# Top-k attention heads: three of four counts of the widest row tile on VectorE, and eight heads per turn of the loop

**Trace summary.** The page is one execution under the profiler, slowest core; times in us unless marked ns, Lnnn a source line. Parts: engine busy times, 40 slices in busy tenths (PEclk is TensorE's granted clock), DMA queues, the critical chain, the costliest instruction groups (busy, mean ns, idle before and its releaser), DMA issues. The chain is left out here.

```text
span 7043.3 us, 119970 instructions
## 1 busy us (share of the span) xinstructions
PE 5284.9 (75%) x33440; PEld 3013.1 (43%) x33505; DVE 4499.3 (64%) x10239; ACT 3556.8 (50%) x6865; POOL 1685.2 (24%) x5169
## 2 busy tenths in 40 slices
PE   7896677967997689969554676666666764799878
PEld 4683565833443334436331333333333332344355
DVE  5334784355775677731586888888888875577531
ACT  2132221212664246632104999999999980266522
POOL 0303003030000000000003667666666660000000
PEclk9898887987998889979776777877878777799989
DMA  1331002324444254420021111111111102544310
GB/s 33 135 113 47 0 0 77 114 93 120 77 70 83 103 94 73 73 69 0 11 83 58 32 34 34 31 35 33 32 35 32 33 24 72 142 70 73 75 32 24
DMA packets 322193, 417.62 MB, mean 59 GB/s; under 512 B 61665, under 2 KB 208994, under 8 KB 321570
## 3 DMA queue, kind: packets, MB, share of 16 engines
q1 hardware_dynamic: 309282, 377.45, 22.6%
q0 software_dynamic: 12288, 33.57, 1.5%
HBM read 257.57 MB, written 152.04 MB: 58 GB/s over the span
## 5 line engine op out<-in xcount | busy, mean ns | idle before, releaser
L2204 ACT ACTIVATE attn_b_heads_signs<-attn_b_heads_scores,attn_b_heads_at_now 128x256 bf16<-128x256 f32 (+6 forms) x1792 | 1463.9, 818 | 68.1 <-POOLq L2345 32.5
L1736 ACT ACTIVATE ffn_heads_pt<-ffn_heads_sct 128x1024 f32<-128x1024 f32 (+3 forms) x768 | 588.7, 810 | 364.2 <-PE ffn_heads_sct L1667 280.4
L1789 DVE TENSOR_REDUCE ffn_heads_nmax<-ffn_heads_sc 128x1 f32<-128x512 f32 (+1 forms) x896 | 586.2, 688 | 162.5 <-PE ffn_heads_sc L1641 93.0
L2096 PE MATMUL attn_b_heads_sc<-attn_b_heads_ka,attn_b_heads_qa 96*128 96x512 bf16 (+3 forms) x768 | 319.1, 498 | 469.2 <-DVE attn_b_heads_scores L2383 371.8
L1638 PE MATMUL ffn_heads_sc<-ffn_heads_ks,ffn_heads_qs 96*128 96x512 bf16 (+3 forms) x1536 | 486.5, 346 | 71.7 <-DMA ffn_heads_v<-v_rows 57.8
L2438 DVE MAX8 attn_b_heads_below<-attn_b_heads_sc 128x8 f32<-128x256 f32 (+6 forms) x448 | 371.4, 833 | 119.5 <-issue 83.6
L2383 DVE TENSOR_SCALAR_CACHE_REDUCE attn_b_heads_scores<-attn_b_heads_sc 128x128 f32<-128x128 f32 (+7 forms) x512 | 373.3, 757 | 87.4 <-PE attn_b_heads_sc L2099 72.2
L1663 PE MATMUL ffn_heads_sct<-ffn_heads_qs,ffn_heads_ks 99*128 99x512 bf16 (+3 forms) x1536 | 411.9, 331 | 12.7 <-ACT ffn_heads_pt L1736 11.9
L2415 DVE TENSOR_SCALAR_CACHE_REDUCE attn_b_heads_above<-attn_b_heads_scores,attn_b_heads_below 128x256 bf16<-128x256 f32 (+6 forms) x448 | 363.2, 873 | 41.6 <-POOL attn_b_heads_below L2322 41.6
L1736 ACT ACTIVATE attn_a_heads_pt<-attn_a_heads_sct 128x1024 f32<-128x1024 f32 (+3 forms) x384 | 297.3, 812 | 175.6 <-PE attn_a_heads_sct L1667 135.8
L2222 ACT ACTIVATE attn_b_heads_pt<-attn_b_heads_sct 128x512 f32<-128x512 f32 x576 | 334.7, 591 | 88.6 <-PE attn_b_heads_sct L2150 87.5
(11 more groups left out here) (438 smaller groups left out, 12331.0 us busy)
## 6 DMA issues: line engine op xcount, KB each, us to landing
qk<-ffn_qkv_part SPq DMA_DIRECT2D x96, 256.0 KB, 2.2
ffn_heads_qs<-qk SPq DMA_DIRECT2D x192, 128.0 KB, 4.4
ffn_heads_ks<-qk SPq DMA_DIRECT2D x192, 128.0 KB, 7.0
ffn_xs<-rows_sorted SPq DMA_DIRECT2D x36, 512.0 KB, 4.2
products_sorted<-ffn_y SPq DMA_DIRECT2D x36, 512.0 KB, 3.2
v_rows<-ffn_qkv_vt SPq DMA_DIRECT2D x8, 2048.0 KB, 8.0
ffn_heads_v<-v_rows SPq DMA_DIRECT2D x32, 512.0 KB, 8.9
qk<-attn_a_qkv_part SPq DMA_DIRECT2D x48, 256.0 KB, 2.1
```

The source lines that it names most:

```text
L1736: nc.scalar.activation(pt[:, j % PT, 2 * p:2 * p + 2, 0:nb * P], sct[:, p, :, 0:nb * P], ACT.Exp).then_inc(pt_full, 1)
L1789: last = nc.vector.tensor_reduce(flat[:, first:second + 1:step], sc[:, bank, 0:len(fill) * w].rearrange("p (n k) -> p n k", k=w), AX.X, AL ...
L2096: last = nc.tensor.matmul(sc[:, n % 2, lo:hi], q[:, t * P:(t + 1) * P], k[:, lo:hi], start=True, stop=not has and not more)
L2204: last = nc.scalar.activation(signs[:, OFF[t] - P:OFF[t + 1] - P], scores[:, h % 4, OFF[t]:OFF[t + 1]], ACT.Sign, bias=at_now[:, h % 4, 0, ...
```

**Starting point.**

| | before |
|---|---|
| time, median of 3 runs | 7048.38 us (7041.6 to 7049.34) |
| the profiled execution | 7045.16 us, span 7043.3 us |
| PE, DVE, ACT, POOL busy over the span | 5284.9, 4499.3, 3556.8, 1685.2 us |
| Sign of line 2204, over the whole span | x1792, 1463.9 us, and x1792 accumulator reads, 339.3 us |

**Task.**

```python
scores = jnp.einsum('bhqd,bhkd->bhqk', q, k) * scale
minv = jnp.finfo(scores.dtype).min
causal = jnp.tril(jnp.ones((s, s), dtype=bool))[None, None]
scores = jnp.where(causal, scores, minv)
topk = max(1, int(s * SPARSITY))
kth = jax.lax.top_k(scores, topk)[0][..., -1:]
sparse = jnp.where(scores >= kth, scores, minv)
probs = jax.nn.softmax(sparse, axis=-1)
out = jnp.einsum('bhqk,bhkd->bhqd', probs, v)
```

**Modification.** For rounds 0, 1 and 2 ScalarE counts six tiles instead of seven, and VectorE counts the 1024 wide tile, with the threshold compared and summed in one instruction; a second, one-column instruction turns the count into the form that GpSimd expects (1024 - 2 x count). GpSimd waits for both. Round 3 stays as it was. The rounds 0 and 2 of VectorE stand right behind the statistics of the new head, round 1 behind the marks above the last guess. The loop has 7 turns of eight steps.

```diff
-    LEAD, UNROLL, TOTAL, LOOPED = 4, 4, HEADS + 4, HEADS - 4
+    LEAD, UNROLL, TOTAL, LOOPED = 4, 8, HEADS + 4, HEADS - 4
...
-                        if i == BUSY - 1:
+                        if i == tiles - 1:
                             last.then_inc(counted[r], 1)
-                    return [(tile, i) for i in range(BUSY)] if live(h) else []
+                    tiles = BUSY if r == ROUNDS - 1 else BUSY - 1
+                    return [(tile, i) for i in range(tiles)] if live(h) else []
...
                     pool.wait_ge(counted[r], at_step(lambda s: head(s) + 1))
+                    if r < ROUNDS - 1:
+                        pool.wait_ge(last_counted[r], at_step(lambda s: head(s) + 1))
...
+            def count_last(r, h, head, at):
+                if not live(h):
+                    return
+                k = r % 2
+                dve.drain()
+                dve.wait_ge(guessed[r], at(lambda s: head(s) + 1))
+                dve.sem_inc(dve_turn, 1)
+                nc.vector.tensor_scalar(flags[:], scores[:, h % 4, OFF[BUSY]:OFF[TB]], at_now[:, h % 4, 0, BUSY - 1:BUSY], 0.0,
+                                        ALU.is_ge, ALU.add, accum_out=at_least[:, k:k + 1])
+                dve.drain()
+                nc.vector.tensor_scalar(signed[:, h % 4, BUSY - 1:BUSY], at_least[:, k:k + 1], -2.0, float(S),
+                                        ALU.mult, ALU.add).then_inc(last_counted[r], 1)
...
                     dve.drain().then_inc(head_full, 1)
+                count_last(0, s - 1, lambda s: s - 1, at)
+                count_last(2, s - 2, lambda s: s - 2, at)
                 if not live(s - 3):
+                    count_last(1, s - 1, lambda s: s - 1, at)
                     return
...
                                             ALU.is_ge, ALU.add, accum_out=count[:, i:i + 1]).then_inc(above_full, 1)
+                count_last(1, s - 1, lambda s: s - 1, at)
                 dve.drain()
```

More of the change, by code:

```diff
@@ L1976, in topk_heads @@
         count = st.sb("count", [P, BUSY])
+        at_least = st.sb("at_least", [P, 2])
+        flags = st.sb("flags", [P, S], BF16)
         below = st.sb("below", [P, 4, BUSY, 9])
@@ L1998, in topk_heads @@
         counted = [st.sem(f"counted{r}") for r in range(ROUNDS)]
+        last_counted = [st.sem(f"last_counted{r}") for r in range(ROUNDS - 1)]
         above_full, bad_full, cut_full = st.sem("above_full"), st.sem("bad_full"), st.sem("cut_full")
@@ L2240, in emit @@
                         exponentials(j)
-                    run(c2[j * BUSY // NCH:(j + 1) * BUSY // NCH])
+                    run(c2[j * len(c2) // NCH:(j + 1) * len(c2) // NCH])
                 c1 = counts(1, s - 1, lambda s: s - 1)
```

**Outcome.** The edit cost 4.7% of the run time.

The kernel after takes 7374.24 us (median of 4 runs, 7368.44 to 7401.11), against 7045.74 us for the kernel before (4 runs, 7041.6 to 7049.34). The ratio is 1.0474, with a 95% interval of 1.0447 to 1.0501: 328.5 us slower, where 240 us had been forecast. The profiled execution of the kernel after took 7401.11 us, the slowest of its four; its span is 7399.3 us. That of the kernel before took 7045.16 us, so the two traces are 356 us apart.

The account below looks back on a forecast made before the run. VectorE and ScalarE pace the top-k heads nearly equally, afterwards VectorE alone: 31.25 + 5.1 - 0.9 = 35.4 us per step, 61 x 4.2 = 256 us more, some 12 us back at the ends. Predicted 7285 us, range 7225 to 7335.

Parts of the forecast that it names:

- VectorE paces the stage, and ScalarE nearly as much: Top-k heads, 31.25 us per step: ScalarE busy 94%, VectorE 83% with almost no slack, so both pace it nearly equally.
- A count costs 1.7 us, three cost 5.1 us per step: VectorE's three added counts: 1.27 us each plus drains, semaphore turn and one-column operation, none of it hidden.
- 0.9 us of VectorE's waiting would be absorbed: VectorE's waits for TensorE work that follows ScalarE's exponentials, (14.6 + 13.5)/32 = 0.9 us per step, absorb part of the counts.
- The steps at either end give back 12 us: Few steps without score tiles or without cuts stay with ScalarE and get 3.4 us back each, some 12 us.
- The loop saves up to 9 us: Seven fewer loop turns save at most seven ScalarE table loads of 1.28 us, 9 us, by then off the path.
- The way to a faster kernel: VectorE's gaps are ring waits through TensorE and ScalarE; 64 x 3.4 us less, about 6830 us; chance of faster 0.06.

**Why the direction was right and the size wrong.**

The kernel became 328.5 us slower, 7045.74 to 7374.24 us, where 240 us had been forecast, so the time lies above the range of 7225 to 7335 us. Two terms of the forecast's sum failed: it took 0.9 us per step of VectorE's waiting as slack, where 0.34 us was, and it took TensorE's matmuls as fast as before, where a lower clock cost another 0.86 us per step.

**The main cause** is that VectorE, and not the busier ScalarE, set the length of a step, and the change gave VectorE three more counts per step, which run in its own order and hide behind nothing. With the three signs taken off ScalarE and nothing put on VectorE the kernel took 7014.03 us instead of 7038.82, 25 us less. With the three counts put on VectorE, nothing taken off ScalarE and eight steps per turn it took 7376.08 us, as long as with the change. So the work that moved was worth 25 us where it came from, and costs over 330 us where it went.

**VectorE paces the stage, and ScalarE nearly as much: right for VectorE, wrong for ScalarE.** That VectorE would be the only limit with the counts on it held. But it was so before them too: without the three signs on ScalarE a step took 30.90 us instead of 31.28. The forecast took VectorE's part from what ends its waits and not from the busy shares, 94% for ScalarE and 83% for VectorE. The Trainium skill ("Perfetto Trace Analysis", section "Identifying the Most-Contended Engine") goes by occupancy and says to optimize the engine with the highest first. By that rule ScalarE comes first; the measurement says otherwise, with 25 us of gain for 3.4 us less ScalarE work in each of 64 steps, and it decides. VectorE's idle 17% are nearly all drains, semaphore turns, the value load ahead of the cuts (39.4 us in 32 steps of the trace before) and round trips to TensorE, which it pays in every step.

**A count costs 1.7 us, three cost 5.1 us per step: right.** VectorE's step grew by 3.45 us for two counts and by 1.76 us for the third, 5.21 us in all: 1.28 us for the pass, 0.28 us ahead of it, and the one-column operation with its drains.

**0.9 us of VectorE's waiting would be absorbed: wrong.** It was the sum of two waits for TensorE. The one ahead of the copy of the bad counts (14.6 us in 32 steps, 0.46 us per step) went for the most part: the stretch from the first maxima to that copy shrank from 2.20 to 1.86 us, by 0.34 us. The other (13.5 us in 29 times, 0.4 us per step), nearly all of it ahead of the third maxima, is a round trip through TensorE that hardly ever gets shorter: the stretch around it took 0.63 us in the kernel before, 0.60 us at least, and 0.63 us as well with the three signs left out. That kernel's step, 30.90 instead of 31.28 us, bounds the slack at 0.38 us. This mis-sized term made (0.9 - 0.34) x 61 = 34 us.

**A slower clock of TensorE: missing from the sum, which put it at nothing without a reason.** VectorE comes 5.2 us later to the maxima, so TensorE, which has by then done its products for the previous head, waits 4.0 us per step ahead of the count of bad rows. The score matmuls behind that wait then start 0.42 us apart at 512 columns instead of 0.22 us, at 1.2 instead of 2.4 GHz, and the granted clock of the stage (4500 to 5500 us) is 0.73 instead of 0.79. The Trainium skill ("TensorE: Matmul & The Clock Gate", section "Back-to-back issue gap") gives for an isolated matmul of N columns a gap of N/1.2 ns at the lower level and N/2.4 + 2.5 ns at the upper. For 512 columns this makes, as an estimate, 427 and 216 ns, and the traces agree with 0.42 and 0.22 us. VectorE waits for these matmuls, in lockstep over two buffers. It loses 0.42 us between the copy of the bad counts and the third maxima and 0.44 us between the third and the last, 0.86 us per step, 0.86 x 61 = 52 us. With 16 useless matmuls put in TensorE's wait both stretches shrank back to within 0.1 us of before, the granted clock was 0.80, and the stage took 2258.6 instead of 2307.7 us from the first to the last head, 49 us less. The whole program took 7348.41 us, 28 us less than the 7376.08 us of the kernel with the counts added and ScalarE's signs kept, on the same chip. So the clock is shown as the cause of nearly all of the 0.86 us. That the wait of 4.0 us alone lowers it isn't shown: with one count moved instead of three that wait was 0.6 us in most steps, and the matmuls took 516 ns all the same (563 ns with three, 385 ns before).

**The sum.** 5.21 for the counts, 0.86 for the clock, less 0.34 absorbed, are 5.73 us per step, against 5.83 us measured and 4.2 us forecast. The two terms that failed are 34 + 52 = 86 us over 61 steps, and the forecast of 7285 us fell 89 us short. That the two agree this closely is in part luck, since smaller errors cancel: the counts took 0.1 us per step more than forecast, the start of the stage took 49.5 us instead of 28.5 us up to the first head's negated copy, and the code behind the last copy varied by 23 us between the traces.

**The steps at either end give back 12 us: not seen at the start.** The forecast left these steps to ScalarE. From the first statistics to the second head's copy it took 83.8 us before and 90.3 us after, about the 5.8 us that one full step costs more. The last three heads' copies came 4.3 us sooner (79.3 us instead of 83.6 us).

**The loop saves up to 9 us: not in the kernel with the counts.** Eight steps per turn alone gave 18 us in the kernel before (7021.06 against 7038.82), only 6 us of it in the changed stage. With the counts in place, four steps per turn took 7366.89 us (ratio 1.046, 1.0442 to 1.0477) and eight 7374.24 us (1.0474, 1.0447 to 1.0501), no difference that can be told. In the one trace with four the stage was even 25 us shorter from the first to the last copy (2283.1 us against 2307.8), and VectorE lost 0.65 us per step in the two stretches of the maxima instead of 0.86. So up to 0.4 us of the 5.83 us per step may belong to the longer loop together with the counts; why is open.

**The way to a faster kernel, 6830 us by ScalarE's relief of 3.4 us in every step, was no real one.** It needed ScalarE's 3.4 us to be on the path; they were worth 0.38 us per step.

**What to carry to other kernels.**

Before moving work from the busiest engine to a less busy one, look in the waits at which of the two ever waits for the other: an engine at 83% whose gaps are all drains, semaphore turns and round trips has no room. Here even one count of 1.28 us moved to VectorE, with eight steps per turn, took the program to 7146.11 us, 125 us more than with eight steps per turn alone (7021.06 us, on another chip, whose times for the kernel before differ by 4 us); some 20 us of it are a gap of about 3 us once in eight steps that is not explained. Count as slack only how far a gap rises above its shortest instance, not the gap: from the first maxima to the copy of the bad counts it was 2.20 us in the mean and 1.84 us at least, and 0.34 us of it could be filled. And when one engine is made slower, ask whether TensorE gets a longer wait ahead of matmuls that others wait for: its clock may be lower behind it.

**What the runs showed of the hardware.**

- TensorE's clock can cost time where its waiting does not. It waited 4.0 us per step off the path; the 563 ns matmuls behind the wait (385 ns before) cost 0.86 us per step on the path. Useless matmuls in the wait brought the matmuls to 406 ns and made the stage 49 us and the program 28 us faster.
- Slow matmuls behind a wait stood in the kernel before as well, where they could have been seen: the scores of a new head follow a wait of about 6 us and took 616 ns at 512 columns, in the same step in which the matmuls above took 385 ns (4500 to 5500 us):

```profile
L2096 PE MATMUL attn_b_heads_sc<-attn_b_heads_ka,attn_b_heads_qa 96*128 96x512 bf16 x192 | 111.7, 616 | 9.1 <-DVE attn_b_heads_scores L2383 5.0
...
PE attn_b_heads_sc L2096 <- DVE attn_b_heads_scores L2383: 193.9, 64, 6.4
```

- Moving one count alone left the matmuls slow as well (516 ns), with a wait of only 0.6 us ahead of the count of bad rows (16.2 us in 26 times) in place of 4.0 us. How much of TensorE's idle time elsewhere in the step plays into this wasn't taken apart.
- The counts on VectorE cost alike wherever they stand, 1.73 us each for two behind the statistics (3.45 us for both) and 1.76 us for one behind the marks; 0.45 us of it is not the pass over the 1024 columns (1.28 us).
